# Combine weights of the first expert stage: gathered by indirect DMAs from GpSimd in place of broadcasting DMAs from SyncE

## What was changed

In the first expert stage SyncE loads only `expert_rows`, a constant of 9 x 1664 that has a 1 where a hidden row belongs to an expert. GpSimd writes the numbers 8e + b (expert e, block b) with an iota, VectorE turns them into float32, TensorE multiplies them by `expert_rows` (13 small matmuls into one bank), and VectorE casts the result to integers: for each chunk and block a column of 128 indices. GpSimd then fetches each tile by one indirect DMA from `comb_rows`, seen as 72 rows of 512, one index for each partition. Six are issued ahead of the first product, and one after each product, six chunks ahead. The second stage keeps SyncE's loads.

```diff
             expert_phase(nc, sem, "e1", ps, x, xnT, wgate, wup, wdown, comb_rows[0], comb_stored, ident, q_head,
-                         stats=stats, beside=nxt)
+                         stats=stats, beside=nxt, expert_rows=c_expert_rows)
...
-    CW, HIDDENS, DOWN_AFTER = 8, 4, 4
+    CW, AHEAD, HIDDENS, DOWN_AFTER = 8, 6, 4, 4
...
     def cw_count(n):
+        if expert_rows is not None:
+            return 16 * (n // CW + 1)
         return 16 * sum(len(pieces[m % CH]) for m in range(n % CW, n + 1, CW))
...
+        if expert_rows is not None:
+            rows_loaded, numbered = sem(tag + "_rows_loaded"), sem(tag + "_numbered")
+            named, indexed = sem(tag + "_named"), sem(tag + "_indexed")
+            chosen = tb("chosen", [E + 1, CH * P])
+            number = tmp.enter_context(nc.sbuf_tensor(tag + "_number", [E + 1, NB], I32))
+            numbers = tb("numbers", [E + 1, NB])
+            index = tmp.enter_context(nc.sbuf_tensor(tag + "_index", [P, CH, NB], I32))
...
         @block.tensor
+            if expert_rows is not None:
+                pe.wait_ge(rows_loaded, 16)
+                pe.wait_ge(numbered, 2)
+                for c in range(CH):
+                    last = pe.matmul(ps[:, YT, c * NB:(c + 1) * NB], chosen[:, c * P:(c + 1) * P], numbers[:],
+                                     start=True, stop=True)
+                last.then_inc(named, 1)
             for s in range(N + DOWN_AFTER + DRAIN):
...
         @block.gpsimd
         def _(pool):
+            def gather(n):
+                blk, c = divmod(n, CH)
+                table = comb_rows.rearrange("e (b t) -> (e b) t", b=NB)
+                pool.indirect_dma_start(cw[0:rows[c], n % CW, :], None, table,
+                                        bass.IndirectOffsetOnAxis(ap=index[0:rows[c], c, blk:blk + 1], axis=0)
+                                        ).then_inc(cw_loaded[n % CW], 16)
+
+            if expert_rows is not None:
+                pool.iota(number[:], [[1, NB]], base=0, channel_multiplier=NB).then_inc(numbered, 1)
+                pool.wait_ge(comb_stored, 16 * (NB // 2))
+                pool.wait_ge(indexed, 1)
+                for n in range(AHEAD):
+                    gather(n)
             for n in range(N):
                 r = rows[n % CH]
                 pool.wait_ge(silued, n + 1)
...
                 pool.tensor_tensor(part[0:r, n % 2, :], silu[0:r, n % 2, :], cw[0:r, n % CW, :],
                                    ALU.mult).then_inc(weighted, 1)
+                if expert_rows is not None and n + AHEAD < N:
+                    if n + AHEAD >= CW:
+                        pool.wait_ge(weighted, n + AHEAD - CW + 1)
+                    gather(n + AHEAD)
                 beside.beside_pool(pool, n)
...
         @block.vector
             prime(dve, added)
+            if expert_rows is not None:
+                dve.wait_ge(numbered, 1)
+                dve.tensor_copy(numbers[:], number[:]).then_inc(numbered, 1)
+                dve.wait_ge(named, 1)
+                dve.tensor_copy(index[:].rearrange("p c b -> p (c b)"), ps[:, YT, 0:CH * NB]).then_inc(indexed, 1)
...
         @block.sync
-            if sums_stored is None:
-                sp.wait_ge(comb_stored, 16 * (NB // 2))
-            else:
-                sp.wait_ge(comb_stored, 16 * COMB_DMAS)
+            if expert_rows is not None:
+                sp.dma_start(chosen[:], expert_rows[0:E + 1, :]).then_inc(rows_loaded, 16)
+                return
+            sp.wait_ge(comb_stored, 16 * COMB_DMAS)
             for n in range(NB * CH):
```

More of the change, by code:

```diff
@@ L544, in expert_phase @@
 def expert_phase(nc, sem, tag, ps, x, xnT, wgate, wup, wdown, comb_rows, comb_stored, ident, room, stats=None,
-                 out_dram=None, beside=None, sums_stored=None):
+                 out_dram=None, beside=None, sums_stored=None, expert_rows=None):
     gated = sem(tag + "_gated")
```

## The program it belongs to

```python
def ffn(x):                                   # 4096 tokens, 8 experts + 1 shared, 176 hidden units each
    probs = softmax(x @ gate_w.T)
    topk_w, topk_i = top_k(probs, 2)
    topk_w = topk_w / sum(topk_w)
    combine = sum(one_hot(topk_i, 8) * topk_w[..., None], axis=1)      # (tokens, experts)
    g = einsum('th,ehi->eti', x, w_gate)
    u = einsum('th,ehi->eti', x, w_up)
    eo = einsum('eti,eih->eth', silu(g) * u, w_down)
    out = einsum('te,eth->th', combine, eo)
    so = silu(x @ sw_gate) * (x @ sw_up) @ sw_down
    return out + sigmoid(x @ shared_gate_w.T) * so

x = x + 0.5 * ffn(layernorm(x))
x = x + attention(layernorm(x))
x = x + 0.5 * ffn(layernorm(x))
```

## The kernel as it stood

| | us |
|---|---|
| median of 3 runs | 1855.23 (1853.47 to 1857.81) |
| span of the profiled execution | 1854.1 |
| TensorE busy in the span | 1748.6 (94%) |
| VectorE busy | 1602.9 (86%) |
| ScalarE busy | 1473.6 (79%) |
| GpSimd busy | 383.8 (21%) |
| first expert stage, GpSimd's products (L684), first and last start | 73.0 and 295.7 |

### One profiled run, no edit

One profiled execution on the slowest core, in us unless ns is written; L12 is line 12 of the kernel. 1 busy time (PEld: TensorE's weight loads), 2 busy tenths in 40 slices (PEclk: granted clock), 3 DMA queues, 4 the chain that ended last, 5 costly groups with the idle time before them and its releaser, 6 DMA issues. The chain is left out here.

```text
span 1854.1 us, 38632 instructions
## 1 busy us (share of the span) xinstructions
PE 1748.6 (94%) x14911; PEld 750.5 (40%) x14911; DVE 1602.9 (86%) x1965; ACT 1473.6 (79%) x2757; POOL 383.8 (21%) x561
## 2 busy tenths in 40 slices
PE   5699998979999999999999999999999999899998
PEld 3488776712222222222222222222222222477886
DVE  7466775689999999999999999999999999477665
ACT  3355564629999999999999999999999998656555
POOL 3366552210000000000000000000010000165665
PEclk9799997759999999999999999999999999999999
DMA  4464340220010001000000001000101011174442
GB/s 108 85 130 127 105 113 8 86 102 3 21 35 23 22 24 34 21 22 27 31 21 22 30 28 47 22 30 30 44 22 33 25 42 21 34 141 112 132 133 77
DMA packets 66612, 100.72 MB, mean 54 GB/s; under 512 B 12357, under 2 KB 34374, under 8 KB 65916
## 3 DMA queue, kind: packets, MB, share of 16 engines
q1 hardware_dynamic: 62177, 96.10, 19.6%
q10 hardware_dynamic: 4187, 2.12, 0.4%
q0 software_dynamic: 64, 0.04, 0.0%
HBM read 86.52 MB, written 11.30 MB: 53 GB/s over the span
## 5 line engine op out<-in xcount | busy, mean ns | idle before, releaser
L1270 DVE TENSOR_REDUCE at_mx<-ps 128x1 f32<-128x1024 f32 x1024 | 1167.8, 1216 | 13.3 <-PE ps L1199 13.1
L1158 ACT ACTIVATE at_prob<-ps 128x512 f32<-128x512 f32 x2048 | 1111.1, 596 | 63.4 <-PE ps L1223 42.4
L1235 PE MATMUL ps<-at_prob,vals 128*32 128x256 f32 x8192 | 655.0, 391 | 15.0 <-ACT at_sums L1163 15.0
L1199 PE MATMUL ps<-k_head,q_head 48*128 48x512 bf16 x2048 | 640.3, 388 | 13.2 <-PEq L795 7.0
L1223 PE MATMUL ps<-q_head,k_head 51*128 51x512 bf16 x2048 | 630.2, 382 | 5.0
L1235 PEld LDWEIGHTS ps<-at_prob,vals 128*32 128x32 f32 x8192 | 162.2, 108 | 428.2 <-ACT at_prob L1158 403.5
L684 POOL TENSOR_TENSOR e_part<-e_silu,e_cw 128x512 f32<-128x512 f32 (+1 forms) x208 | 268.0, 1290 | 206.7 <-ACT e_silu L655 99.6
L1223 PEld LDWEIGHTS ps<-q_head,k_head 51*128 51x128 bf16 x2048 | 130.2, 93 | 434.6 <-ACT at_prob L1158 404.5
L697 DVE TENSOR_TENSOR ps<-e_part,ps 128x512 f32<-128x512 f32 (+1 forms) x208 | 144.5, 695 | 147.3 <-POOL e_part L684 144.8
L1088 POOL TENSOR_TENSOR at_mparts<-at_neg,at_zero 128x8 bf16<-128x8 f32 x64 | 12.8, 200 | 1103.7 <-DVE at_neg L1278 1103.7
L655 ACT ACTIVATE e_silu<-ps 128x512 f32<-128x512 f32 (+1 forms) x208 | 124.2, 597 | 123.4 <-PE ps L611 121.5
(11 more groups left out here) (256 smaller groups left out, 1229.2 us busy)
## 6 DMA issues: line engine op xcount, KB each, us to landing
e_cw<-comb_rows SPq DMA_DIRECT2D x80, 256.0 KB, 3.4
e_cw<-comb_rows SPq DMA_DIRECT2D x32, 224.0 KB, 3.3
e_cw<-comb_rows SPq DMA_DIRECT2D x32, 192.0 KB, 3.3
q_head<-q_rows SPq DMA_DIRECT2D x64, 96.0 KB
k_head<-k_rows SPq DMA_DIRECT2D x64, 96.0 KB
e_cw<-comb_rows SPq DMA_DIRECT2D x32, 160.0 KB, 3.0
e_cw<-comb_rows SPq DMA_DIRECT2D x48, 96.0 KB, 2.8
e_cw<-comb_rows SPq DMA_DIRECT2D x32, 128.0 KB, 3.2
```

Source lines behind the costliest of these rows:

```text
L1158: act.activation(prob[:, t % PROBS, c, :], ps[:, S + n % SRING, :], ACT.Exp).then_inc(exped, 1)
L1199: made = pe.matmul(ps[:, M + 2 * (r % MRING) + one, :], q[h % BUFS][HALF:HALF + KR, tile * P:(tile + 1) * P], k[h % BUFS][HALF:HALF + KR, ...
L1235: done_one = pe.matmul(ps[32 * j:32 * j + 32, O, half * HALF_BLK:(half + 1) * HALF_BLK], vals[h % BUFS][:, g, :], prob[:, t % PROBS, j // ...
L1270: dve.tensor_reduce(mx[u % BUFS][:, j // 2, j % 2:j % 2 + 1], ps[:, at:at + 2, :].rearrange("p a t -> p (a t)"), AX.X, ALU.max).then_inc(m ...
```

## Forecast, written ahead of the run

TensorE was taken to set the pace before, GpSimd after the change at 2.5 us a chunk; +36 us of pace and +4 us of start gave +40 us, hence 1896 us, 8 times in 10 between 1864 and 1932.

## Timing with the edit

The kernel now needs 2.6% more time.

The changed kernel took 1904.01 us (median of 4 runs, 1903.0 to 1905.83) against 1856.28 us for the kernel before in the same comparison: ratio 1.0262, 95% interval 1.0247 to 1.0276, or 47.7 us slower. The spans of the profiled executions, 1902.5 and 1854.1 us, lie 48.4 us apart.

What follows compares the result with a forecast made beforehand.

Steps and rivals of the forecast that it cites:

- TensorE sets the pace and GpSimd has 0.76 us free: First expert stage, 150 to 200 us: nine matmuls a chunk keep TensorE busy; GpSimd idles 0.76 to 0.79 us between products.
- SyncE's issues lay on no path that sets the end: Weight-tile loads: about 160 issues leave SyncE, which issued early enough that after the first chunks no product waits.
- An indirect DMA takes 1.1 us and 0.1 us of dispatch, so a step is 2.5 us: GpSimd between products: 1.29 + 1.1 + 0.1 = 2.5 us a chunk, above TensorE's 2.05; issue estimated at 1.0 to 1.3 us.
- At the 0.67 us of a plain DMA the gathers would fit, and a lighter start would leave 1853 us: Opposite outcome: an indirect issue of at most 0.67 us fits GpSimd's 0.76 us idleness; 1853 us; faster by over 0.2%: 0.05.
- At 2.5 us a step the side work of VectorE is swallowed, and the stage takes 104 steps of it, 260 us: Stage's products: the 2.5 us pace absorbs VectorE's late side work; 104 x 2.5 = 260 us instead of 224, +36 us.
- The start costs 4 us: Stage start: six gathers, 6.6 us, precede the first product, which starts near 76 us instead of 73.0; +4 us.

## Review

### Why the prediction was right

The kernel became 47.7 us slower (1904.01 against 1856.28 us; ratio 1.0262, interval 1.0247 to 1.0276), where 40 us were forecast. The main cause is GpSimd's time. In each of 104 steps it multiplies a SiLU tile by a tile of combine weights (1.29 us), and TensorE's nine matmuls of 512 columns need 2.05 us a step, so 0.76 us were free. An indirect DMA occupies GpSimd for 0.99 us with a gap of 0.16 us ahead of it. The sum, 2.46 us, is more than TensorE's 2.05, and GpSimd became what sets the pace: the products of the stage took 262.0 us instead of 222.7.

That it is this occupancy and not the arrival of the tiles is shown by two runs. With the tiles loaded by SyncE as before and the indirect DMAs issued beside them for data that nobody reads, the products took 260.9 us, and the kernel 1898.19 us against 1855.73. With every second tile gathered and the others loaded by SyncE, GpSimd's two steps of 1.29 us and one indirect DMA fit into TensorE's time, the products took 224.7 us, and the kernel took 1867.0 us, 11.3 us more than before. In its profiled execution the first product came 9.8 us later than before, and 2.6 of these had been lost ahead of the stage.

Point by point:

- *TensorE sets the pace and GpSimd has 0.76 us free.* Right. TensorE was busy for 50.00 of 50 us with 221 matmuls before, for 46.06 us with 189 after, and again for 50.00 with 221 when half of the gathers were gone.
- *SyncE's issues lay on no path that sets the end.* Right: taking all 160 away gave nothing that the traces show, and with SyncE issuing all of them the products still came 2.46 us apart.
- *An indirect DMA takes 1.1 us and 0.1 us of dispatch, so a step is 2.5 us.* Nearly: 0.99 us and 0.17 to 0.18 us of gaps, 2.46 us. Nothing nearer than the plain DMA's 0.67 us was in the trace before, so that the estimate came near is partly luck. The Trainium skill, "DMA: Bandwidth & Descriptors", section "SWDGE vs HWDGE vs iDMA", says that for a DMA issued from GpSimd software on its cores computes the descriptors. The traces agree as far as they go: GpSimd is busy 0.99 us for each. What it does in that time they do not show.
- *At the 0.67 us of a plain DMA the gathers would fit, and a lighter start would leave 1853 us.* Wrong in both parts, though neither was needed for the forecast. It set 0.67 us alone against the 0.76 free ones; with the 0.17 to 0.18 us of gaps the step would have been 2.14 us, a little more than TensorE's 2.05 (an estimate from these rows). And the start became heavier, not lighter: with half of the gathers, where TensorE set the pace again, the kernel still took 11.3 us more than before.
- *At 2.5 us a step the side work of VectorE is swallowed, and the stage takes 104 steps of it, 260 us.* The sum was right (262.0), the step was not. From 84 to 240 us GpSimd waited for no other engine, but beside the next normalization it still stood idle for 14.8 us (12.6 for ScalarE's SiLU, 2.2 for VectorE). The last six products have no gather behind them. Added up: 103 products of 1.29 us, 98 gathers of 1.17 us with their gaps, and 14.8 us make 262.3 us. That 260 us came so near is partly luck: a shorter step and the missing gathers at the end took off about what the idle time put on. The 39.3 us of pace, where 36 were forecast, also come from the base: from first to last start the products took 222.7 us before, not 224.
- *The start costs 4 us.* Wrong in size: the first product came 10.7 us later (83.7 against 73.0). The prediction let the gathers begin when the combine weights are stored, at 69.5 us, and left out the making of the index table. That is a chain through four engines within the stage: the constant's load is issued at 68.36 us, the 13 matmuls start at 70.63, the cast at 75.06, the first gather at 76.21. It cost 6.7 us: with the table ready, the stores' landing released the first gather at 69.5 us. Half of the table's matmuls ran at the lower level of TensorE's clock (0.5), which made them some 1.4 us longer. The other 4.0 us are six gathers in a row (7.5 us) in place of the 4.0 us from SyncE's first load to the first product before (69.0 to 73.0), and 0.5 us by which the stores landed later. With the table made one stage earlier, the first gather came at 69.5 us and the first product at 77.0, and the kernel took 1895.53 us against 1855.73.

So 39.3 us of pace and 10.7 us of start make 50.0 us, of which 1.6 us came back later in the span; what gave them back was not looked for. The forecast of 36 and 4 us was short above all by the 6.7 us of the table, and by 3.3 us in the pace.

### What to carry to other kernels

Moving DMA issues from an engine that does nothing else onto one that computes is paid in that engine's time, and whether that costs anything is a threshold: set the free time of a step (here 0.76 us) against the full time of an issue with its gaps (here 1.17 us). If only part fits, let part of the transfers move: with half of the gathers the pace was TensorE's again. Here no part of the move gained anything, since the issues had cost no time where they were: half of it still took 11.3 us more. Tables that the first transfer of a stage needs belong into the stage before, where that has room for them; built inside the stage, this one held the first product back by 6.7 us.

### What the runs showed of the hardware that was not expected

An indirect DMA's time on GpSimd hardly depended on its rows or their length. In the kernel after, the gathers of the chunks with 48 rows took 0.90 us, those with 128 rows mostly 0.98 to 1.00 us:

```profile
195.72 0.90 POOL L697 DMA_INDIRECT e_cw<-comb_rows,e_index  x1 [0.16 <-POOL e_part L713]
196.64 1.30 POOL L713 TENSOR_TENSOR e_part<-e_silu,e_cw 128x512 f32<-128x512 f32 x1
198.10 1.00 POOL L697 DMA_INDIRECT e_cw<-comb_rows,e_index  x1 [0.16 <-POOL e_part L713]
```

That is (0.99 - 0.90) / 80 = 1.1 ns a row on top of some 0.85 us. With rows of 512 bytes instead of 2048 it was 0.99 us too. The first of a stage took 1.23 us, the five that followed it without a product between them 0.94 to 0.97 us.

With GpSimd busy almost without a break, some of VectorE's operations from SBUF to SBUF became longer. The first group of four subtractions and scalings of the next normalization, in the timeline before and after:

```profile
209.20 2.14 DVE L1829 TENSOR_SCALAR nx_xn<-x,nx_small 128x128 f32<-128x128 f32 x4
```

```profile
245.70 3.61 DVE L1867 TENSOR_SCALAR nx_xn<-x,nx_small 128x128 f32<-128x128 f32 x4
246.87 1.05 POOL L697 DMA_INDIRECT e_cw<-comb_rows,e_index  x1 [0.16 <-POOL e_part L713]
247.94 1.27 POOL L713 TENSOR_TENSOR e_part<-e_silu,e_cw 128x512 f32<-128x512 f32 x1
```

The six groups that run beside the products and gathers took 1.11 to 2.14 us before and 1.83 to 3.61 us after; the last eight operations, which run after the stage's last product, took 2.14 us in both kernels. A single one is 0.33 us at best and 2.07 us at worst after, 1.38 us at worst before; the median is 0.34 us in both. The group shown ends 0.1 us after GpSimd's product, while the gather beside it was only 0.06 us longer than the others. The Trainium skill, "SBUF — State Buffer", section "Who interferes with whom", says that VectorE in a two-port performance mode and GpSimd contend for a port pair that they share: the one that issues first has it for its whole instruction, and the other waits. In these traces it was mostly VectorE that lost the time. That the port is the reason was not tested by a run.

TensorE's clock fell at the start of the changed stage, and only its first fall cost time. TensorE was idle from 66.8 to 70.6 us, waiting for the constant, and then ran the table's 26 matmul instructions (two for each of the 13). The granted clock was 1.00 until 72.0 us and then 0.50 (the lower level, 1.2 GHz) up to 77 us; the row of the kernel after for 72 to 76 us:

```profile
72.00:76.00 4.00, 4.00 (x19) 3.78 (x19) 0.27 (x1) 0.00 (x0) 0.00 (x0) 0.51 0.00 0
```

The 13 instructions up to the fall took about 1.5 us, the 13 behind it 2.9 us. So the lower clock cost some 1.4 us on the way to the first gather, an estimate from these two stretches. In the run with the indirect DMAs beside SyncE's tiles the clock was 0.50 for all 26, and they took 5.71 us instead of 4.40.

More waits stood behind the first products, and the clock was 0.50 again in this window of the kernel after:

```profile
88.00:92.00 4.00, 4.00 (x11) 3.09 (x10) 2.06 (x4) 2.17 (x4) 3.80 (x4) 0.50 0.64 144
```

There it cost nothing: GpSimd's products still followed each other 2.45 us apart, at 88.62 and 91.07 us, since TensorE was no longer what they waited for.
